# The second stage of a pair in another order, and five weight buffers in the last pair

## What was changed

Five things move. (1) In `down_step`, the split of chunk b's tile i is done at unit i + 1 instead of i + 2, and ahead of the residual sums, which go to units 1 and 2 instead of 2 and 3. (2) Centring and scaling of the next pair's second half go from units 0 to 3 to units 3 to 6; the recurrence's last item starts at unit 3 instead of 0, the next pair's first item at 11 instead of 10; the right-hand operands are made and split at units 8 to 21 instead of 13 to 23. (3) The reload of chunk b's tiles has four buffers instead of three, and in all pairs but the first its first four loads are issued in the first stage's last two steps. (4) The queue's order within a unit is down weights, hidden tile, then `r_unit` or up weights. (5) In the last pair, down weights of chunk b go through five buffers (two `vring`, three `wring`), and the last output is stored in four tiles.

```diff
+HIDB = 4
+ADD_A_AT = {1: (0, 1), 2: (2, 3)}
+CENTRE_AT, SCALE_AT = {3: 0, 5: 1}, {4: 0, 6: 1}
+WKV_LAST_AT, WKV_FIRST_AT = 3, 11
+MADE_AT = {8: 0, 10: 1, 12: 2, 14: 3}
+HIGH_AT = {8: 0, 9: 1, 10: 2, 11: 3, 13: 4, 15: 5, 17: 6}
+LOW_AT = {9: 0, 11: 1, 13: 2, 16: 3, 19: 4, 20: 5, 21: 6}
...
+LAST_RING = 5
...
+            def load_down_last(s, i):
+                slot, turn_ = i % LAST_RING, i // LAST_RING
+                if i < 2:
+                    wait(sp, da_done, s, ND - 1 + i)
+                elif i < LAST_RING:
+                    wait(sp, u_done, s, 7 * (FT - 1) + 2 * (slot - 2) + 2)
+                else:
+                    wait(sp, db_done, s, i + 1 - LAST_RING)
+                place, loaded = (vring, v_loaded) if slot < 2 else (wring, w_loaded)
...
             def down_step(s, n):          # the queue
...
+                if is_last(s):
+                    if n < 2:
+                        load_down_last(s, n)
+                    elif n - 2 + LAST_RING < ND:
+                        load_down_last(s, n - 2 + LAST_RING)
+                else:
                     if n < 2:
                         load_down_b(s, n)
                     if 4 <= n < 2 + ND:
                         load_down_b(s, n - 2)
...
+                if HIDB <= n + 2 < ND:
+                    load_hidden_b(s, n + 2)
+                if not is_last(s):
+                    if n + 3 < R_UNITS:
+                        load_r(s + 1, n + 3)
...
             over_pairs(sp, pair)
-            store_out(PAIRS - 1, 1)
-            wait(sp, out_stored, PAIRS - 1, 32)
+            for tt in range(TT):
+                wait(sp, out_ready, PAIRS - 1, TT + tt + 1)
+                sp.dma_start(out[((2 * PAIRS - 1) * TT + tt) * P:((2 * PAIRS - 1) * TT + tt + 1) * P, :],
+                             res[:, tt, :]).then_inc(out_stored, 16)
...
             def down_step(s, n):          # ScalarE
...
-                    if 2 <= n < 2 + ND:
-                        hidden_b_hi(s, n - 2)
-                    if n == 1:
+                    if 1 <= n < 1 + ND:
+                        hidden_b_hi(s, n - 1)
+                    if n == WKV_LAST_AT + 1:
                         rectified(s, 7)
+                    if n == WKV_LAST_AT + 2:
                         exponentials(s, 7)
...
             def down_step(s, n):          # VectorE
...
-                    if n in (2, 3):
-                        add_residual(s, 0, range(2 * n - 4, 2 * n - 2))
-                    if 2 <= n < 2 + ND:
-                        hidden_b_lo(s, n - 2)
-                if with_r and n < 4:
-                    centre(r, 1, n // 2) if n % 2 == 0 else scale(r, 1, n // 2)
-                if with_d and n < 8:
-                    wkv(s, 7, n)
+                    if 1 <= n < 1 + ND:
+                        hidden_b_lo(s, n - 1)
+                    if n in ADD_A_AT:
+                        add_residual(s, 0, ADD_A_AT[n])
+                if with_r:
+                    if n in CENTRE_AT:
+                        centre(r, 1, CENTRE_AT[n])
+                    if n in SCALE_AT:
+                        scale(r, 1, SCALE_AT[n])
+                if with_d and 0 <= n - WKV_LAST_AT < 8:
+                    wkv(s, 7, n - WKV_LAST_AT)
```

More of the change, by code:

```diff
@@ L89 @@
 SLOTS = 3
+HIDB = 4
[5 more added lines that the diff above has]
+LOW_AT = {9: 0, 11: 1, 13: 2, 16: 3, 19: 4, 20: 5, 21: 6}
+FIRST_MADE_AT = {n: n - 13 for n in range(13, 17)}
+FIRST_HIGH_AT = {n: n - 13 for n in range(13, 20)}
+FIRST_LOW_AT = {n: n - 17 for n in range(17, 24)}
+LAST_RING = 5
 def build(nc, x, x_t, w_units, vectors, hadamard, out):
@@ L144, in build @@
         raw = [sb(f"raw{i}", [P, C]) for i in range(RAW)]
-        hidb = [raw[i] for i in range(SLOTS)]
+        hidb = [raw[i] for i in range(HIDB)]
         z = sb("z", [P, 2, N])
@@ L194, in build @@
         v_loaded = [sem(f"v_loaded{i}") for i in range(2)]
-        hidb_loaded = [sem(f"hidb_loaded{i}") for i in range(SLOTS)]
+        hidb_loaded = [sem(f"hidb_loaded{i}") for i in range(HIDB)]
         fb_stored = counted("fb_stored", 16 * FT)
@@ L385, in load_down_b @@
                 sp.dma_start(vring[i % 2][:, :, :].bitcast(f32), d_from(DOWN_B[i])).then_inc(v_loaded[i % 2], 16)
+            def load_down_last(s, i):
[7 more added lines that the diff above has]
+                place, loaded = (vring, v_loaded) if slot < 2 else (wring, w_loaded)
+                k = slot if slot < 2 else slot - 2
+                sp.dma_start(place[k][:, :, :].bitcast(f32), d_from(DOWN_B[i])).then_inc(loaded[k], 16)
             def store_hidden_b(s, j):
@@ L395, in load_hidden_b @@
             def load_hidden_b(s, i):
-                if i < SLOTS:
+                if i < HIDB:
                     wait(sp, fb_stored, s, 16 * (i + 1))
                 else:
-                    wait(sp, hb_lo, s, i - 2)
-                sp.dma_start(hidb[i % SLOTS][:, :], spilled[i]).then_inc(hidb_loaded[i % SLOTS], 16)
+                    wait(sp, hb_lo, s, i + 1 - HIDB)
+                sp.dma_start(hidb[i % HIDB][:, :], spilled[i]).then_inc(hidb_loaded[i % HIDB], 16)
             def load_rows(r, q):
@@ L472, in next_units @@
                         load_u(s + 1, 0, 3)
+                elif i < 3:
+                    load_down_last(s, 2 + i)
             def next_down(s, j):
@@ L477, in next_down @@
                     if i is not None:
-                        load_down_a(s, i + 2) if i + 2 < ND else load_down_b(s, i + 2 - ND)
+                        load_down_a(s, i + 2)
             def up_step(s, j):
@@ L488, in up_step @@
                 next_down(s, j)
+                if j >= FT - 2:
+                    for i in range(2 * (j + 2 - FT), 2 * (j + 3 - FT)):
+                        load_hidden_b(s, i)
             def down_step(s, n):
[L492 to L497, removed]
-                    if n == 1:
[L499 to L506, removed]
+                if n == 0:
+                    store_hidden_b(s, FT - 1)
+                    if is_first(s):
+                        for i in range(HIDB):
+                            load_hidden_b(s, i)
+                if n == 1:
+                    store_att_b(s, 2)
+                if is_last(s):
[4 more added lines that the diff above has]
+                else:
                     if n < 2:
@@ L510, in down_step @@
                         load_down_b(s, n - 2)
-                    if n >= 2 + ND and with_r:
+                    if n >= 2 + ND:
                         load_down_a(s + 1, n - 2 - ND)
[L513 to L520, removed]
+                if HIDB <= n + 2 < ND:
[3 more added lines that the diff above has]
+                        load_r(s + 1, n + 3)
+                    else:
+                        load_u(s + 1, 0, n + 3 - R_UNITS)
+                if n == 4:
+                    store_out(s, 0)
+                if n == 12:
+                    store_att_b(s, 3)
+                if n == 10:
+                    load_residual(s, 1)
             def load_raw(m):
@@ L652, in _ @@
             over_pairs(sp, pair)
-            store_out(PAIRS - 1, 1)
-            wait(sp, out_stored, PAIRS - 1, 32)
+            for tt in range(TT):
+                wait(sp, out_ready, PAIRS - 1, TT + tt + 1)
+                sp.dma_start(out[((2 * PAIRS - 1) * TT + tt) * P:((2 * PAIRS - 1) * TT + tt + 1) * P, :],
+                             res[:, tt, :]).then_inc(out_stored, 16)
+            wait(sp, out_stored, PAIRS - 1, 16 + 16 * TT)
         @block.gpsimd
@@ L747, in down_b_weights @@
             def down_b_weights(s, i):
+                if is_last(s):
+                    slot, turn_ = i % LAST_RING, i // LAST_RING
+                    if slot < 2:
+                        pe.wait_ge(v_loaded[slot], 16 * (s * 20 + turn_ + 1))
+                        return vring[slot]
+                    pe.wait_ge(w_loaded[slot - 2], 16 * ((s - 1) * 24 + 12 + FT + turn_ + 1))
+                    return wring[slot - 2]
                 pe.wait_ge(v_loaded[i % 2], 16 * (s * 20 + i // 2 + 1))
@@ L984, in hidden_b_hi @@
             def hidden_b_hi(s, i):
-                act.wait_ge(hidb_loaded[i % SLOTS], 16 * (s * HIDB_TURNS[i % SLOTS] + i // SLOTS + 1))
+                act.wait_ge(hidb_loaded[i % HIDB], 16 * (s * HIDB_TURNS[i % HIDB] + i // HIDB + 1))
                 if i >= SLOTS:
@@ L990, in hidden_b_hi @@
                     wait(act, da_done, s, ND - 2 + i)
-                act.activation(hid[(i + ND) % SLOTS][:, 0, :], hidb[i % SLOTS][:, :], ACT.Copy).then_inc(hb_hi, 1)
+                act.activation(hid[(i + ND) % SLOTS][:, 0, :], hidb[i % HIDB][:, :], ACT.Copy).then_inc(hb_hi, 1)
             def rectified(r, w):
@@ L1115, in down_step @@
                 if with_d:
-                    if 2 <= n < 2 + ND:
-                        hidden_b_hi(s, n - 2)
-                    if n == 1:
+                    if 1 <= n < 1 + ND:
+                        hidden_b_hi(s, n - 1)
+                    if n == WKV_LAST_AT + 1:
```

(40 more changed lines are left out.)

## The computation

```python
xn = _layernorm(x)
# attention branch
shifted = jnp.pad(xn, ((0, 0), (1, 0), (0, 0)))[:, :-1]
xr, xk, xv = (mu * xn + (1.0 - mu) * shifted for mu in (mu_r, mu_k, mu_v))
r, k, v = xr @ Wr.T, xk @ Wk.T, xv @ Wv.T
wkv = wkv_v4(k, v, wkv_w, wkv_u)        # stabilised recurrence over the 2048 steps
att = (jax.nn.sigmoid(r) * wkv) @ Wo.T
# feed-forward branch
hidden = jax.nn.silu(xn @ W1.T) * (xn @ W3.T)
ffn = fwht(hidden) @ W2.T
return x + att + ffn
```

## Baseline

| what | before |
| --- | --- |
| median of 3 runs | 2912.65 us (2909.1 to 2914.51) |
| profiled execution, its own time | 2913.48 us |
| its span in the profile | 2911.0 us |
| TensorE matmul busy | 2712.1 us (93%) |
| VectorE busy | 2197.5 us (75%) |
| ScalarE busy | 1317.8 us (45%) |
| mean granted TensorE clock | 0.977 |
| DMA | 699.31 MB, 240 GB/s |

### One profiled run, no edit

One profiled execution on the slowest core, in us unless ns is written; L12 is line 12 of the kernel. 1 busy time (PEld: TensorE's weight loads), 2 busy tenths in 40 slices (PEclk: granted clock), 3 DMA queues, 4 the chain that ended last, 5 costly groups with the idle time before them and its releaser, 6 DMA issues.

```text
span 2911.0 us, 37402 instructions
## 1 busy us (share of the span) xinstructions
PE 2712.1 (93%) x11584; PEld 2190.6 (75%) x11584; DVE 2197.5 (75%) x2954; ACT 1317.8 (45%) x2107; POOL 231.2 (8%) x180
## 2 busy tenths in 40 slices
PE   5888879999899998999989998999989999899997
PEld 3576657888777887788867887778877788778875
DVE  4588886788766887688866888678876788667782
ACT  4654454444454444544444444444445344454341
POOL 2076730000000000000000000000000000000000
PEclk9999999999999999999999999999999999999999
DMA  9678666786677876687766876768767787667666
GB/s 303 233 256 267 214 221 235 241 283 218 206 261 249 264 230 210 244 274 243 237 234 215 266 249 219 249 235 283 216 209 260 253 261 228 224 234 235 228 198 225
DMA packets 247526, 699.31 MB, mean 240 GB/s; under 512 B 33152, under 2 KB 33280, under 8 KB 246784
## 3 DMA queue, kind: packets, MB, share of 16 engines
q1 hardware_dynamic: 247296, 696.56, 71.5%
HBM read 583.15 MB, written 113.31 MB: 239 GB/s over the span
## 4 chain that ended last, share of the span: by engine, by line
PE 74%; DMA 5%; DVE 4%; issue 2%; ACT 2%; POOL 0%; SPq 0%; ACTq 0%; DVEq 0%
PE gamma L782 10%; PE gamma L784 10%; PE gamma L785 10%; PE acc L792 9%; PE acc L793 8%; PE acc L794 8%; DMA vring<-d_split 5%; PE gamma L864 3%; PE gamma L866 3%; PE gamma L865 3%; PE alpha L782 2%; PE alpha L784 2%; PE alpha L785 2%; PE alpha L866 1%; PE alpha L865 1%
## 5 line engine op out<-in xcount | busy, mean ns | idle before, releaser
L957 ACT ACTIVATE step<-gamma 128x512 f32<-128x512 f32 x512 | 306.1, 598 | 840.0 <-PE gamma L785 821.1
L792 PE MATMUL acc<-vring,hid 128*128 128x512 f32 x1280 | 515.9, 403 | 100.4 <-DVE hid L1356 64.3
L782 PE MATMUL gamma<-xs_high,wring 128*128 128x512 f32 x1280 | 503.2, 393 | 41.4 <-POOL wring L667 19.3
L793 PE MATMUL acc<-vring,hid 128*128 128x512 f32 x1280 | 506.2, 395 | 0.0
L794 PE MATMUL acc<-vring,hid 128*128 128x512 f32 x1280 | 505.9, 395 | 0.0
L785 PE MATMUL gamma<-xs_low,wring 128*128 128x512 f32 x1280 | 501.7, 392 | 0.0
L784 PE MATMUL gamma<-xs_high,wring 128*128 128x512 f32 x1280 | 501.4, 392 | 0.0
L792 PEld LDWEIGHTS acc<-vring,hid 128*128 128x128 f32 x1280 | 244.9, 191 | 184.7 <-issue 62.4
L1237 DVE SCALAR_TENSOR_TENSOR step<-xt,vec,step 128x512 f32<-128x512 f32 x192 | 145.2, 760 | 304.8 <-ACT step L926 304.6
L782 PEld LDWEIGHTS gamma<-xs_high,wring 128*128 128x128 f32 x1280 | 241.8, 189 | 99.5 <-issue 26.1
L938 ACT ACTIVATE mix<-step 128x512 fp32r<-128x512 f32 x192 | 120.9, 630 | 371.9 <-PE gamma L866 330.5
(11 more groups left out here) (107 smaller groups left out, 4602.1 us busy)
## 6 DMA issues: line engine op xcount, KB each, us to landing
wring<-u_split SPq DMA_DIRECT2D x336, 512.0 KB, 4.1
vring<-d_split SPq DMA_DIRECT2D x300, 512.0 KB, 4.5
wring<-r_split SPq DMA_DIRECT2D x180, 512.0 KB, 3.7
raw<-spilled SPq DMA_DIRECT2D x160, 256.0 KB, 4.8
spilled<-step SPq DMA_DIRECT2D x128, 256.0 KB, 4.2
wlast<-u_split SPq DMA_DIRECT2D x112, 256.0 KB, 3.4
u_split<-wring SPq DMA_DIRECT2D x48, 512.0 KB, 3.2
res<-x SPq DMA_DIRECT2D x16, 1024.0 KB, 8.0
```

Source lines behind the costliest of these rows:

```text
L782: pe.matmul(bank[:, :], w[:, 0, col], high, start=fresh and kt == 0, stop=False, skip_group_check=True)
L792: pe.matmul(acc[tt][:, :], a[:, 0, col], w[:, 0, :], start=first, stop=False)
L793: pe.matmul(acc[tt][:, :], a[:, 1, col], w[:, 0, :], start=False, stop=False)
L957: act.activation(to, bank[:, :], ACT.Copy).then_inc(u_copied, 1)
```

## Forecast, written ahead of the run

TensorE, busy 93% of the span, was taken to bound the kernel. Savings of 63 + 4 + 18 + 1 = 86 us gave 2827 us, 8 times in 10 between 2806 and 2862.

## Timing with the edit

Faster: a run takes 4.5% less time than it did.

| what | before | after |
| --- | --- | --- |
| median of the runs | 2913.58 us (4 runs) | 2781.49 us (4 runs, 2778.25 to 2783.15) |
| ratio, 95% interval | | 0.9547 [0.9531, 0.9564] |
| profiled execution, its own time | 2913.48 us | 2782.27 us |
| its span | 2911.0 us | 2780.5 us |
| mean granted TensorE clock | 0.977 | 0.992 |

The change took 132.1 us off the median, 4.5%, where 86 were forecast. From the page of the kernel after: span, busy rows, the granted clock by slices, and the shares by engine of the chain that ended last.

The account below looks back on a forecast made before the run.

Parts of the forecast that it names:

- The wait at the start of the second stage: Seven pairs' second stages: earlier split, later recurrence and centring remove TensorE's wait and slow next unit; 9 us each, 63 us.
- The loads of down weights ahead of the others in the queue: Queue order within a unit: down weights' loads stand ahead of the other loads, saving about 4 us.
- Five weight buffers in the last pair: Last pair's down units: loads start four units ahead, first weights still wait some 2 us; 18 of 24 us saved.
- Storing the last output by tiles: Last output: storing it tile by tile saves 1 us.
- The way to slower that was named: VectorE falls behind 1.5 us a unit for 13 units, 19 us against 10 saved in seven pairs: 2975 us; slower 0.03.

## Afterwards

### Why the prediction was right in direction and too small

The kernel went from 2913.58 to 2781.49 us; 2827 had been forecast, 2806 at the lowest. So 132.1 us were saved where 86 were forecast. The forecast had four terms; of the 46 us that it lacks, 31 are in the second.

1. *The wait at the start of the second stage, forecast at 63 us.* TensorE stood 8.5 us in each of seven pairs until the second chunk's first hidden tile was split, and ran slowly behind it. By the distances between the starts of its matmuls 75.8 us were lost there before the change and 3.9 after: 72 us, 9 more than forecast. The 63 were 9 us a pair, from one pair that lost 10.1; the seven lost 10.8 on average and keep 0.6. The forecast gave several reasons at once, without weighing them: the split a unit earlier and ahead of the residual sums, and recurrence and centring moved to units 3 and later. The runs show that the last counts most. With the split put back to its old unit in the changed kernel, the time rose by only 13.1 us. With recurrence and centring put back and the split left early, it rose by 77.6 us, and TensorE waited as long as ever, but for the residual sums. With recurrence and centring in their old units the earlier split and sums saved nothing: 76.0 us were lost at this place. By the timeline of that run the delay came from the recurrence's exponentials: ScalarE, which takes its operations in program order, stood 5.6 us for the recurrence's arguments and spent 4 us on the exponentials, with the mix operations behind them, and VectorE stood 5.1 us for those mixes with the sums behind. In the kernel before the split stood behind them as well, and TensorE waited for that. Moving the recurrence's last item alone, in the kernel before, took 48.2 us off, 39.6 of them at this place; how the other 32 divide between centring, the sums and the split, the runs do not fully show. **The later start of the recurrence, and with it of the centring, is the main cause of the measured gain, by the 77.6 us that came back when it was undone with the split left early.**

2. *The loads of down weights ahead of the others in the queue, forecast at "about 4 us".* This is the step that failed: the term is the right one, but much too small. The trace of before shows 34.6 us lost in the rest of the seven second stages, and none after; by the profile's list 2.3 of them are waits for a later tile's split, which the forecast counted with the first tile's. With the queue's old order put back alone, 42.5 us were lost there and the kernel took 2825.99 us, 44.5 more. The old order put a load whose buffer was free behind one that had to wait for another product, and then issued 1280 KB together; in one stretch, in which an output store was landing too, the down weights were needed 5.5 us after their issue and used after 7.1. The new order issues them as their buffer comes free, 8 us before they are used. The 4 us had no derivation; with 34.6 in their place the sum would have been 117 us and the time 2796. The profile's list of waits gave 30.8 us for down weights, 13.4 of them in the last 111 us of the span; the 17.4 that remain lay open to be counted. And that list reads short stalls too low, as the last section shows.

3. *Five weight buffers in the last pair, forecast at 18 us of 24.* Nineteen down products of that stage went from 72.1 to 54.2 us, 17.9 less, and the stage as a whole from 86.6 to 67.2. With two buffers put back it took 79.9 us, and the kernel 14.3 more. So the sum of this term came out, but not for the buffers alone: they account for 12.7 of the 19.4 us gained in the stage, and a third of the gain did not need them.

4. *Storing the last output by tiles, 1 us.* The span behind the last matmul fell by about 2 us; it was not tried alone.

The way to slower that was named, VectorE falling behind by 1.5 us a unit where the durations of its operations add up to more than 5.5 us, did not come: behind the first down product of chunk b and the unit that follows it no stall of TensorE is left in the seven second stages. The split's earlier unit has a small part in that: with it a unit later 3.1 us were lost there.

The Trainium skill's page "Perfetto Trace Analysis", section "Optimization Strategy", says that a gap which repeats on the engine that should be saturated can mean too few buffers. For the weights in the last pair that held. For the 8.5 us of each pair it did not: with four reload buffers instead of three and an earlier reload, but the old units, the gap was there again, 9 us a pair.

### What to carry to other kernels

When an engine waits, follow its releaser back through the program order of the engine that released it, not only to the operation named: the late operation here was a copy or a sum of 0.6 us, and what made it late was 4 us of another chain's work, ahead of it on a third engine. A chain in which two engines hand over to each other several times should not be started in the units where a third engine needs either of them at once. In a queue that issues in order, sort loads by when their buffers come free: one that must still wait holds up all that stand behind it and then sends them off together.

### What was not expected of the hardware

The profile's list of waits makes short stalls smaller than they are. A matmul's record lasts 0.39 us while the next starts 0.2267 behind it, so each wait is counted from 0.16 us after TensorE had run out of work, and a shorter one not at all. A wait that is listed with 8.33 us is 8.49 by the starts, and in the second stage of one pair of the kernel before, behind that wait, 3.1 us were listed where the starts show 5.6 lost:

```profile
PE acc L792 <- DMA vring<-d_split: 3.1, 6, 0.9
```

A long wait costs more than its length. Three windows of the changed kernel with recurrence and centring put back to start at unit 0: the wait, and twice the 5 us behind it (start and end, length, busy us and count of PE, PEld, DVE, ACT and POOL, then the granted clock, DMA share and GB/s).

```profile
766.00:774.00 8.00, 0.00 (x0) 0.00 (x0) 2.91 (x5) 7.43 (x12) 0.00 (x0) 0.68 0.03 11
774.00:779.00 5.00, 4.76 (x11) 3.80 (x12) 5.00 (x8) 1.70 (x4) 0.00 (x0) 0.50 0.64 197
779.00:784.00 5.00, 5.00 (x23) 4.04 (x23) 3.45 (x5) 1.77 (x3) 0.00 (x0) 0.99 0.74 220
```

TensorE did nothing in the first, and the granted clock was 0.50 in the second: the lower of its two levels, 1.2 instead of 2.4 GHz, in which 11 matmuls took the 5 us that 22 take at full clock. Behind these matmuls it was back at 0.99. After the change the mean over the span is 0.992 instead of 0.977. The Trainium skill's page "TensorE: Matmul & The Clock Gate", section "Part 1: The HAM clock gate (the "warmup" mystery)", says that the slow state is the default and that activity releases it; these windows agree.

The ring has a cost at its start. In the last pair of the kernel after, the queue issues three ring loads ahead of the weights of the first chunk's last down product (L384), for which TensorE then stood 3.06 us; with two buffers that wait was 0.98. The weights were issued 2.7 us before TensorE wanted them in both kernels; behind the ring's loads they took 5.6 us to land, without them 3.5.

```profile
2701.58 3.72 SPq L410 DMA_DIRECT2D wring<-d_split  x2
...
2708.38 0.32 SPq L410 DMA_DIRECT2D wring<-d_split  x1
2711.10 0.32 SPq L384 DMA_DIRECT2D vring<-d_split  x1
```

```profile
2716.85 0.47 PE L835 MATMUL acc<-vring,hid 128*128 128x512 f32 x1 [3.06 <-DMA vring<-d_split]
```
